# Weight units loaded in four chained pieces of 256 KB

### What does this kernel compute?

```python
x = x + _L0_xattn_ref(_layernorm(x), ctx_512, Wq, Wkv_expand, Wout)      # stage x0
x = x + _L0_attn_ref(_layernorm(x), Wq, Wk, Wv, Wb, bb, Wo)              # stage a0
x = x + _L0_ffn_ref(_layernorm(x), gate_w, up_w, down_w, scales)         # stage f0
x = x + _L1_xattn_ref(_layernorm(x), ctx_512, Wq, Wkv_expand, Wout)      # stage x1
x = x + _L1_attn_ref(_layernorm(x), qkv_w, qkv_b, out_w, out_b, slopes)  # stage a1
x = x + _L1_ffn_ref(_layernorm(x), weight, bias)                         # stage f1
```

### Which lines change?

Each unit is loaded by four transfers (`PIECES`), each of a quarter of its columns or of its k slices. From the third unit on, the sync engine waits before the second, third and fourth piece until the piece before has landed. The first two units have their four pieces issued without waits. The consumers wait for all four pieces (`UNIT_LANDED`, 64 in place of 16 per unit). What is loaded, where to and in what order is as before.

```diff
+PIECES = 4
+UNIT_LANDED = 16 * PIECES
...
-                dst = raw[:, j % 2, :]
-                if name.endswith("kv"):
-                    dst = dst[:, 0:1024]
-                else:
-                    dst = dst.rearrange("p (k n) -> p k n", k=KT)
-                sp.dma_start(dst, w[name]).then_inc(raw_loaded[j % 2], 16)
+                width = 256 if name.endswith("kv") else 512
+                for i in range(PIECES):
+
+                    if j >= 2 and i:
+                        sp.wait_ge(raw_loaded[j % 2], UNIT_LANDED * (j // 2) + 16 * i)
+                    src = w[name][:, width * i:width * (i + 1)] if name.endswith("kv") else w[name][:, i, :]
+                    sp.dma_start(raw[:, j % 2, width * i:width * (i + 1)], src).then_inc(raw_loaded[j % 2], 16)
...
-                    act.wait_ge(raw_loaded[j % 2], 16 * (j // 2 + 1))
+                    act.wait_ge(raw_loaded[j % 2], UNIT_LANDED * (j // 2 + 1))
...
-                    dve.wait_ge(raw_loaded[j % 2], 16 * (j // 2 + 1))
+                    dve.wait_ge(raw_loaded[j % 2], UNIT_LANDED * (j // 2 + 1))
```

### Where does the old version spend its time?

One profiled execution on the slowest core, in us unless ns is written; L12 is line 12 of the kernel. 1 busy time (PEld: TensorE's weight loads), 2 busy tenths in 40 slices (PEclk: granted clock), 3 DMA queues, 4 the chain that ended last, 5 costly groups with the idle time before them and its releaser, 6 DMA issues.

```text
span 802.9 us, 36845 instructions
## 1 busy us (share of the span) xinstructions
PE 704.7 (88%) x17032; PEld 585.4 (73%) x17032; DVE 583.4 (73%) x1086; ACT 254.5 (32%) x451; POOL 100.1 (12%) x190
## 2 busy tenths in 40 slices
PE   2899998989898899868859999997999999999765
PEld 1688886767677777656859898976787888888554
DVE  3799868888688878877793453547996687677545
ACT  3444323323233233322662432435442121121111
POOL 3011122011010110100001010103011010011222
PEclk9999999999899999979989999999999999999789
DMA  8233100010101001100130030004300000000002
GB/s 291 88 91 93 49 7 7 5 57 4 56 5 56 5 8 52 47 13 9 50 107 25 1 119 1 2 5 164 112 11 2 4 2 3 3 2 2 2 27 78
DMA packets 16618, 33.50 MB, mean 42 GB/s; under 512 B 2001, under 2 KB 2129, under 8 KB 16465
## 3 DMA queue, kind: packets, MB, share of 16 engines
q1 hardware_dynamic: 15952, 30.10, 11.3%
q0 software_dynamic: 512, 1.05, 0.7%
HBM read 29.05 MB, written 2.10 MB: 39 GB/s over the span
## 4 chain that ended last, share of the span: by engine, by line
PE 72%; DVE 14%; issue 9%; ACT 2%; DMA 2%; POOL 1%; SPq 0%; DVEq 0%; ACTq 0%; POOLq 0%
PE ps L1082 18%; PE ps L968 12%; PE ps L972 10%; PE ps L970 10%; PE ps L1249 10%; PE ps L1281 6%; PE ps L1001 3%; PE ps L1072 2%; PE ps L1124 1%; DVE stats L650 1%; DMA raw<-x_wq 1%; DVE row_max L670 1%; DVE sc L668 1%; POOL norm L386 1%; DVE kT L720 1%
## 5 line engine op out<-in xcount | busy, mean ns | idle before, releaser
L968 PE MATMUL ps<-wt,a_hi 128*128 128x512 f32 x256 | 109.1, 426 | 8.9 <-DVE a_lo L655 8.9
L970 PE MATMUL ps<-wt,a_hi 128*128 128x512 f32 x256 | 103.5, 404 | 1.3 <-issue 1.3
L972 PE MATMUL ps<-wt,a_lo 128*128 128x512 f32 x256 | 103.8, 406 | 0.0
L1082 PE MATMUL ps<-solve 32*32 32x64 f32 (+1 forms) x5120 | 82.3, 216 | 22.4 <-issue 12.8
L1082 PEld LDWEIGHTS ps<-solve 32*32 32x32 f32 x5120 | 73.6, 109 | 37.8 <-issue 26.6
L383 POOL TENSOR_SCALAR norm<-mean_var 128x1 f32<-128x1 f32 x48 | 12.7, 264 | 614.6 <-DVE mean_var L651 614.3
L1249 PE MATMUL ps<-a_hi,wt 128*128 128x256 f32 x320 | 75.9, 281 | 1.8 <-issue 1.8
L1249 PE MATMUL ps<-a_lo,wt 128*128 128x256 f32 x320 | 75.5, 278 | 0.0
L464 ACT ACTIVATE ex<-sc 128x512 f32<-128x512 f32 x32 | 20.2, 632 | 154.7 <-DVE sc L671 154.7
L968 PEld LDWEIGHTS ps<-wt,a_hi 128*128 128x128 f32 x256 | 49.6, 194 | 20.4 <-issue 9.3
L1082 PEld LDWEIGHTS ps<-kT,qT 32*32 32x32 f32 x4096 | 40.3, 106 | 30.3 <-issue 21.4
(11 more groups left out here) (113 smaller groups left out, 1391.3 us busy)
## 6 DMA issues: line engine op xcount, KB each, us to landing
raw<-gate_w SPq DMA_DIRECT2D x3, 1024.0 KB, 5.4
raw<-up_w SPq DMA_DIRECT2D x3, 1024.0 KB, 5.2
raw<-down_w SPq DMA_DIRECT2D x3, 1024.0 KB, 5.3
raw<-a_wqkv SPq DMA_DIRECT2D x3, 1024.0 KB, 5.2
raw<-x_wq SPq DMA_DIRECT2D x2, 1024.0 KB, 6.6
raw<-x_wo SPq DMA_DIRECT2D x2, 1024.0 KB, 5.5
raw<-a_wo SPq DMA_DIRECT2D x2, 1024.0 KB, 5.7
out<-xres SPq DMA_DIRECT2D x8, 256.0 KB, 2.0
```

Of the source, the lines that this page charges most:

```text
L968: nc.tensor.matmul(dst, hi(k), w_hi_of(k), start=(k == 0), stop=False)
L970: nc.tensor.matmul(dst, hi(k), w_lo_of(k), start=False, stop=False)
L972: last = nc.tensor.matmul(dst, lo(k), w_hi_of(k), start=False, stop=(k == nk - 1))
L1082: last = nc.tensor.matmul(dst(h, rows), lhs(h, rows), rhs(h, rows), start=True, stop=True)
```

### How fast was the old version?

| | |
|---|---|
| time, median of 3 runs | 810.8 us |
| profiled execution | 804.66 us, span 802.9 us |
| PE (TensorE) busy | 704.7 us, 88% |
| DVE (VectorE) busy | 583.4 us, 73% |
| ACT (ScalarE) busy | 254.5 us, 32% |
| PEld (weight loads of TensorE) busy | 585.4 us, 73% |
| DMA queue q1 | 15952 packets, 30.10 MB, 11.3% of 16 engines' span |
| chain that ended last | PE 72%, DVE 14%, issue 9%, ACT 2%, DMA 2% |

### What happened to the run time?

Change in run time: +1.8%.

The changed kernel took 825.12 us, the median of 4 runs (818.73 to 826.25), beside 810.54 us before (809.52 to 812.22). The ratio is 1.0177 with a 95% interval of 1.0136 to 1.0219: 11.0 to 17.8 us of 810.54, with the medians 14.6 us apart.

The account below looks back on a forecast made before the run. The prediction took TensorE to bound the kernel over most of its span, with three loads lacking slack: 5.2 + 3.2 + 5.4 = 13.8 us on 810.8 gives 824.6 us, range 817.5 to 830 us.

Parts of the forecast that it names:

- output weights of the first stage: Start of the kernel: this load is on the chain of waits for 5.54 us, so chaining adds 5.2 us.
- third down unit: First down projection: issued at 401.56 us, read at 409.11; landing at 412.3 us it holds VectorE for 3.2 us.
- query weights of the last attention: Last attention: ScalarE takes them on landing at 545.25 us, VectorE waits for the exponentials behind; nearly all shows, 5.4 us.
- The length of a chained unit: Loads from the third on: four 2.6 us pieces plus about 0.1 us wake-ups, some 10.7 us, 5.3 us more.
- The other loads: Remaining chained loads: each also starts after the pieces of the one before, but keeps a margin; nothing in the sum.
- pieces of 2.0 us: Chained loads, low case for the range: quicker pieces would give about 9 us in all.
- The other side: Chained loads: pieces under 1.4 us apart land no later than one transfer; about 810 us; chance within 0.3% 0.04.

### Why was the prediction right, and where a term was short?

**The main cause.** Each unit is a chain of four transfers, each of which waits for its predecessor to land, so it pays the time from issue to landing four times: 11.3 us from 554.12 us on, where one transfer of 1 MB took 5.2 us. Three of the 24 units, the output weights of the first stage, the third down unit and the query weights of the last attention, are read by an engine that has nothing else to do and that others wait for. With these three alone in chained pieces, the kernel was 1.67% slower than before (ratio 1.0167, interval 1.0128 to 1.0206; all 22 in chains gave 1.0177); with all others chained and these three whole, it was not slower (ratio 0.9944, interval 0.9912 to 0.9976). With all units in pieces and no waits between them the ratio was 0.9973 (0.9947 to 0.9998). So it is the waits and not the size or the number of the transfers, and it is those three places.

**The length of a chained unit.** The prediction took 2.6 us for a piece of 256 KB and 0.1 us to wake the queue, 10.7 us in all, which is 5.4 us more than the 5.3 us of a single transfer (it once says 5.3 us more). A piece took 2.7 us (median), the queue went on after 0.02 us, and the three units took 11.6, 10.8 and 11.3 us. The first piece of the output weights of the first stage took 3.86 us, with the last large transfer of the activations still under way. The Trainium skill, in DMA: Bandwidth & Descriptors, section Anatomy of one DMA, splits a transfer issued from GpSimd into some 2.0 us that do not depend on its size, most of them spent until the landing is confirmed, and a part that grows with the bytes. These transfers come from the sync engine, and their medians of 2.7, 3.7 and 5.2 us for 256, 512 and 1024 KB lie near a line with (5.2 - 2.7) / 3 = 0.83 us for each 256 KB and 1.9 us left over: in the fixed part the trace agrees. By estimate from this line a chain of four pays 3 x 1.9 = 5.7 us more than one transfer; the query weights took 11.3 - 5.2 = 6.1 us more.

**The output weights of the first stage: +5.2 us foretold.** ScalarE took them at 24.85 us in place of 19.48, 5.4 us later. This near hit is in part luck: the chain took 11.6 us where 10.7 were reckoned, but it also began 0.7 us earlier (13.23 us in place of 13.91), as the first units came in pieces without waits. By the seventh tile (taken from VectorE's layer norm statistics, an operation that runs 48 times in either trace: its 7th started at 68.96 us in place of 62.03) the delay was 6.9 us. This term of the sum was too small, because it ended at the wait and took what stands behind it at its old length. In the kernel before, TensorE ran at the lower clock until 22.0 us (its 128x512 multiplications start 0.43 us apart up to there and 0.23 us apart from there on; the 1.00 of the first row below holds only from 22.0 us on) and was at full speed when the first score multiplications came, after 1.08 us of idle time. In the changed kernel it stood idle for 8.27 us before them, and the granted clock was 0.50, 1.2 in place of 2.4 GHz, when they came, as the windows show (start and end; length; busy time of PE, PEld, DVE, ACT and POOL with counts; granted clock, DMA share, GB/s). Before:

```profile
20.00:28.00 8.00, 6.92 (x151) 5.56 (x150) 5.87 (x8) 3.37 (x5) 0.00 (x0) 1.00 0.56 191
28.00:36.00 8.00, 5.34 (x212) 4.40 (x214) 5.94 (x12) 4.55 (x7) 1.84 (x4) 0.98 0.11 31
```

After:

```profile
20.00:28.00 8.00, 2.25 (x12) 1.62 (x10) 1.21 (x1) 3.15 (x5) 0.00 (x0) 0.86 0.40 131
28.00:34.00 6.00, 3.48 (x132) 3.13 (x133) 4.62 (x8) 0.63 (x1) 0.00 (x0) 0.50 0.45 131
```

The first score multiplications, which VectorE waits for, took 1.93 us there against 1.29 us before, and so they did in the two other kernels with a longer wait here (the three units alone chained; two pieces of 512 KB), while they stayed at 1.29 us with no waits between the pieces and with this unit whole. So 0.6 us of the 1.5 us behind the wait are the clock at the scores. Not all of the rest is the wait's: the kernel without waits between the pieces took the output weights at 19.47 us, no later than before, and was still 1.0 us late at the seventh tile, with a granted clock of 0.57 from 34 to 42 us against 0.79 in the kernel before. The kernel before, then the one without waits:

```profile
34.00:42.00 8.00, 6.32 (x105) 5.35 (x106) 3.73 (x7) 1.90 (x4) 1.64 (x4) 0.79 0.01 2
```

```profile
34.00:42.00 8.00, 6.53 (x99) 5.37 (x100) 3.72 (x7) 1.37 (x2) 1.84 (x4) 0.57 0.01 2
```

Measured against the kernel without waits, the first term is 6.0 us. The Trainium skill, in TensorE: Matmul & The Clock Gate, section What's actually happening, says that the engine's clock is halved after idle time and full after sustained work; the clock of 0.50 at the scores after 8.27 us of idle time agrees.

**The third down unit: +3.2 us foretold.** VectorE waited 3.32 us for it and was 3.2 us later behind it. This term was right in size, and with two chained pieces of 512 KB the wait was gone, as two landings one after the other of some 3.7 us fit into the 7.55 us that lay between issue (401.56 us) and first read (409.11 us) in the kernel before.

**The query weights of the last attention: +5.4 us foretold.** ScalarE took them 20.15 us later than before (565.40 against 545.25) when all was already 14.05 us late: 6.1 us. Its exponentials, and VectorE behind them, followed at once. TensorE again restarted at a granted clock of 0.50, in the 6 us from 570 us on: the next 128 score multiplications took 1.93 us, where in the kernel before they took 1.29 us. About 1 us was given back over the next two tiles, and 5.6 us stayed.

**The other loads, which the prediction says "keep a margin".** They cost nothing, but this step was wrong as it stands: not all of them were on time. ScalarE waited for several of them, 2.96 us at 574.08 us for one, and that wait still left 2.79 us of idle time ahead of its next exponentials. With these loads chained and the three others whole the kernel was not slower (ratio 0.9944). The margin was in ScalarE's list and not in the load.

**The sum.** 13.8 us foretold; 15.7 us by the starts of the layer norm statistics behind each of the three places (6.9, 3.2 and 5.6 us), 14.6 us by the medians, with an interval of 11.0 to 17.8 us. The first term was 1.7 us too small and the last one 0.2 us. Against the trace of the kernel without waits between the pieces the three are 5.97, 3.46 and 5.50 us, 14.9 us together. That 824.6 us came within 0.5 us of the measured 825.12 is more than the method can promise, as the runs of the changed kernel alone lie 7.5 us apart (818.73 to 826.25). The prediction also says that pieces of 2.0 us would give about 9 us in all; by its own terms (8.3 us a unit) it is 2.8 + 0.8 + 3.1 = 6.7 us, and it is this that its lower bound of 817.5 us stands for. The other side, in which pieces would follow each other in under 1.4 us, did not come: they took 2.7 us.

The 3.9 us that the profiled executions before and after differ by in the stage with the triangular solve are not put down to the waits. From the 9th to the 20th of those statistics the kernel before took 307.2 us, the changed one 311.1, the one without waits 312.5, the one with all chained but the three units 313.8, the one with two pieces of 512 KB 315.5, and the one with only three units chained (all loads in this stage being the single transfers of before) 317.0 us. No load is waited for in that stage in any of them. What makes it longer or shorter was not isolated; the kernel before has the shortest one, in an execution (804.66 us) that was quicker than all its timed runs.

### What carries over to other kernels?

Splitting a load is harmless as long as the pieces are under way together; a wait for each landing before the next issue pays the fixed part of a transfer once per piece. What that costs is estimated load by load: take the time from issue to first use before the change, subtract the new length, and then see whether the engine that reads it has idle time behind the read before anything that others wait for. Here 3 of the 22 chained loads failed that test and made the whole 1.8%. A longer stall can cost more than its own length where TensorE comes back at the lower clock: 0.6 us more for the first score multiplications here.

### What did the runs show of the hardware?

- A wait on a landing costs the issuing queue almost nothing: the next piece was issued 0.02 us after the last had landed. The whole price is the transfer's own time to landing.
- Four overlapping pieces of 256 KB were as good as one transfer of 1 MB: each took 3.5 to 3.7 us (medians of the gate, up, down and attention input weights), against 2.7 to 2.8 us one at a time, and ScalarE waited 0.5 us more for the unit.
- After 8.27 us without work TensorE did its 128 small score multiplications in 1.93 us at a granted clock of 0.50; after 1.08 us without work they took 1.29 us at 1.00. The delay at the start of the kernel grew from 5.4 us to 6.9 us behind the wait; 0.6 us of that are these multiplications, and about 1 us of growth is also in the kernel without waits.
